# The stops of GpSimd ahead of every second gather in the first mix pass are taken out

### Which function is being tuned?

```python
xn = _layernorm(x)                                   # x: 6250 x 256
# gnn: 200000 edges sorted by dst, 32 relations made of 8 bases
weight = jnp.einsum('rb,bio->rio', w_comp, bases)
xw = jnp.einsum('ni,rio->nro', xn, weight)
gnn = relu(segment_sum(xw[src, rel_type] * norm, dst))
# mix: linear attention with 8 heads over all nodes, two layer norms, an MLP
KV = jnp.einsum('nshd,nshv->nhdv', K, v)             # first pass over the nodes
mix = ...                                            # second pass, needs KV whole
x = x + gnn + mix
# 8 experts, three matrices each, weighted by a softmax over the nodes' mean
x = x + ffn(_layernorm(x))
```

### What does the change do?

The first 16 iterations take the loop that has no stop, which now covers iterations 0 to 35. From iteration 36 on, the stops stay, and only their count begins at zero there. `steps`, which both versions call, does the clearing and the wait only if it is given a third argument.

```diff
-CALM_END, LIGHT_END = 16, 36
+LIGHT_END = 36
...
-            with pool.Fori(0, CALM_END // SETS) as i:
+            with pool.Fori(0, LIGHT_END // SETS) as i:
                 for u in range(SETS):
-                    steps(SETS * i + u, u, SETS * i + u)
-            with pool.Fori(0, (LIGHT_END - CALM_END) // SETS) as i:
-                for u in range(SETS):
-                    steps(SETS * i + CALM_END + u, u)
+                    steps(SETS * i + u, u)
             with pool.Fori(0, (ITERS - LIGHT_END) // SETS) as i:
                 for u in range(SETS):
-                    steps(SETS * i + LIGHT_END + u, u, SETS * i + CALM_END + u)
+                    steps(SETS * i + LIGHT_END + u, u, SETS * i + u)
             for it in range(ITERS - ITERS % SETS, ITERS):
-                steps(it, it % SETS, it - LIGHT_END + CALM_END)
+                steps(it, it % SETS, it - LIGHT_END)
```

### What did one profiled run look like?

How to read it: one execution, slowest core, us unless ns; L and a number is a source line. 1 busy time by engine, 2 the same in 40 slices (tenths; PEclk the granted TensorE clock), 3 DMA queues, 4 the chain that set the end, 5 groups by cost and what they waited for, 6 DMA issues and landing times.

```text
span 3578.6 us, 63058 instructions
## 1 busy us (share of the span) xinstructions
PE 2997.0 (84%) x17948; PEld 2635.9 (74%) x17948; DVE 2233.9 (62%) x5862; ACT 999.4 (28%) x1702; POOL 2080.4 (58%) x2827
## 2 busy tenths in 40 slices
PE   0588986565769999899998999999898999989888
PEld 0477775455658878788787888888787888878767
DVE  5566656455556766767676666666676666666622
ACT  1422321001103333322333323233332333323244
POOL 1465666666556666666666666666666666666500
PEclk9999998777979999999999999999999999999999
DMA  7788887766668888787878878787887877878743
GB/s 177 251 284 283 278 269 237 202 187 207 198 200 267 254 254 252 247 255 242 259 243 260 255 237 265 232 258 251 249 264 233 262 244 249 248 248 252 230 129 127
DMA packets 638149, 853.39 MB, mean 238 GB/s; under 512 B 63579, under 2 KB 515497, under 8 KB 637607
## 3 DMA queue, kind: packets, MB, share of 16 engines
q1 hardware_dynamic: 495087, 536.50, 46.4%
q0 software_dynamic: 95776, 262.27, 25.6%
q10 hardware_dynamic: 46872, 50.02, 4.2%
HBM read 542.52 MB, written 314.58 MB: 240 GB/s over the span
## 4 chain that ended last, share of the span: by engine, by line
PE 57%; issue 13%; DVE 8%; DMA 6%; POOL 5%; another core or an unknown queue 4%; ACTq 3%; ACT 2%; POOLq 0%; DVEq 0%; SPq 0%; PEld 0%; PEldq 0%
PE PS L1843 56%; DMA steps<-normed_nodes,steps 6%; POOL steps L798 4%; DVE steps L1428 3%; DVE h_low L1091 1%; PE PS L1913 1%; DVE steps L1382 1%; ACTq L819 1%; DVE feed L1091 0%; ACT h_high L989 0%; ACT feed L990 0%; DVE feed L1757 0%; ACTq L1024 0%; POOL hold L796 0%
## 5 line engine op out<-in xcount | busy, mean ns | idle before, releaser
L798 POOL DMA_INDIRECT steps<-normed_nodes,steps x1968 | 1961.4, 997 | 1148.9 <-issue 532.2
L1428 DVE SCALAR_TENSOR_TENSOR steps<-steps,PS 128x256 f32<-128x256 f32 x1968 | 943.4, 479 | 885.9 <-PE PS L1843 486.3
L1843 PE MATMUL PS<-steps 128*128 128x128 f32 x7872 | 1203.5, 291 | 289.5 <-issue 132.3
L1843 PEld LDWEIGHTS PS<-steps 128*128 128x128 f32 x7872 | 1108.2, 204 | 394.9 <-issue 284.3
L1843 PE MATMUL PS<-bases_s,feed 128*128 128x256 f32 x1568 | 369.8, 379 | 1.6 <-issue 1.6
L990 ACT ACTIVATE feed<-PS,bnc 128x512 f32<-128x512 f32 (+1 forms) x416 | 307.7, 751 | 171.7 <-PE PS L1843 136.3
L1382 DVE TENSOR_TENSOR steps<-steps 128x512 f32<-128x512 f32 x495 | 330.2, 688 | 4.3
L1843 PEld LDWEIGHTS PS<-bases_s,feed 128*128 128x128 f32 x1568 | 286.8, 190 | 36.4 <-issue 2.1
L989 ACT ACTIVATE h_high<-PS,bnc 128x512 fp32r<-128x512 f32 (+1 forms) x208 | 156.6, 753 | 554.8 <-issue 281.7
L1843 PE MATMUL PS<-w_one,feed 128*128 128x256 f32 (+1 forms) x980 | 299.0, 438 | 2.2 <-issue 2.2
L1843 PE MATMUL PS<-h_high,split_in 128*128 128x512 f32 (+1 forms) x832 | 250.3, 425 | 9.8 <-ACT feed L990 9.8
(11 more groups left out here) (230 smaller groups left out, 2975.7 us busy)
## 6 DMA issues: line engine op xcount, KB each, us to landing
step_sums<-steps SPq DMA_DIRECT2D x492, 512.0 KB
split_in<-expert_split SPq DMA_DIRECT2D x104, 1024.0 KB
feed<-step_sums SPq DMA_DIRECT2D x392, 128.0 KB
steps<-step_types SPq DMA_DIRECT2D x126, 256.0 KB
steps<-normed_nodes,steps POOLq DMA_INDIRECT x1968
w_zero<-in_L_ffn_Wo_dram SPq DMA_DIRECT2D x52, 256.0 KB
w_one<-in_L_ffn_Wo_dram SPq DMA_DIRECT2D x52, 256.0 KB
mixbuf<-mix_hidden SPq DMA_DIRECT2D x50, 256.0 KB
```

The source lines that it names most:

```text
L798: pool.indirect_dma_start(out=ring[:, k, :], out_offset=None, in_=xnD, in_offset=bass.IndirectOffsetOnAxis(ap=idxc[:, u, k:k + 1], axis=0) ...
L1428: dve.scalar_tensor_tensor(acc[:, k % ACCR, :], acc[:, (k - 1) % ACCR, :], keepc[:, k:k + 1], PS[:, a:a + C], ALU.mult, ALU.add).then_inc( ...
L1843: return pe.matmul(o, a, b, start=start, stop=stop)
```

### How fast was the old version?

| what | before |
|---|---|
| median of 3 runs | 3583.84 us |
| profiled execution | 3580.36 us |
| span of the core in the profile | 3578.6 us |
| TensorE busy | 2997.0 us (84%) |
| VectorE busy | 2233.9 us (62%) |
| GpSimd busy | 2080.4 us (58%) |
| ScalarE busy | 999.4 us (28%) |
| all gathers (L798) | 1968 of 997 ns mean |
| DMA, mean over the span | 238 GB/s |

### What happened to the run time?

Faster: a run takes 1.7% less time than it did.

| | before | after |
|---|---|---|
| median of 10 runs | 3573.42 us | 3512.93 us |
| lowest to highest | 3559.29 to 3584.02 us | 3494.07 to 3520.72 us |
| span in the profile | 3578.6 us | 3519.9 us |

The kernel became faster, by a ratio of 0.9828 with a 95% interval of 0.9805 to 0.9852, some 60 us. That is more than the 47 us in which TensorE was idle in the whole stretch that the change touches, so at least 13 us have to come from elsewhere. One run of the kernel before that stood beside the experiments took 11068 us at a granted clock of 0.53; it is left out of every figure here. The page of after first, its span, its busy times and the queue that loads instructions (loads, MB, share of the DMA engines).

A forecast was written before the change was run, and what follows sets the result against it. It held that no single engine was free to speed up, with TensorE and DMA nearly full from 152 to 560 us. 5 to 10 us gained, less a few for contention: 3583.84 - 4, about 3580 us, range 3555 to 3612 us.

The forecast's parts named there:

- the stretch from 152 to 560 us: Stretch the change acts on: no single engine free to speed up, TensorE busy 361.35 of 408 us, DMA engines at 0.88.
- The stops as slack: From 152 to 560 us, stops cost GpSimd about 77 us over 256 gathers, mostly out of its own slack.
- TensorE could win 5 to 10 us: From 152 to 560 us: 5 to 10 us back from earlier rows; TensorE waits 10.7 us for gathered rows.
- a few for contention: From 152 to 560 us: a few microseconds lost as denser gathers meet the pass's loads and stores on busy DMA engines.
- The way to the other side: First pass: unspaced gathers delay step-sum stores, costing some 30 us, about 3614 us; slower by over 1% given 0.13.

### Why was the prediction wrong, and where it was right?

**The main cause.** The gain is made by the place of unchanged code. GpSimd's loop over iterations 36 to 119 has 294 instructions, and its program is loaded in blocks of 8 KB. Before, the loop touched four blocks and was loaded again in each of its passes, with 10.0 loads on the instruction queue to a pass against 5.0 after, where it touches three. A return took 3.65 us from the last gather to the next on average, against 1.88 us after. The change made the code ahead of the loop shorter by 296 instructions, and that moved it. With all stops kept and only 85 increments that never run put ahead of the late loop (87 instructions with their branch), so that it touches three blocks, the kernel took 3521.63 us against 3576.02 us of the kernel before beside it (ratio 0.9855, 0.9827 to 0.9882); the change itself had a ratio of 0.9828. With the first pass as changed and the late loop moved to four blocks, it took 3554.21 us (0.9933).

The Trainium skill, in "Runtime: NRT & Kernel Launch", section "Instruction fetch mechanics", says that instructions are prefetched in order only, and that a taken branch to a target outside the window held "forces a DMA fetch of the target page before execution can continue". By that rule a loop longer than what is held pays at each return, and the traces agree: with the long returns a load began 2.8 to 3.3 us ahead of the gather, and the queue's loads in 1000 us fell from 91 to 47 after the change. The page gives blocks of 16 KiB; GpSimd's loads here were of 8.2 KB (2.19 MB in 267 loads), and its loop was kept where it touched three of them.

**The step that failed.** The prediction summed up the stretch from 152 to 560 us alone and put all that follows at nothing, without a reason. That left out 49 of 60 us: iterations 36 to 119 took 2223.7 us before and 2174.4 us after. By the trace, 20 x (3.65 - 1.88) = 35 us of this are the returns. The fifth gather of a pass also came 0.33 us later, some 7 us in all, and some 7 us more are spread over the second half of the passes. Three other runs with a four-block loop and returns of 3.68 to 3.78 us did not have the delay at the fifth gather and took 2203 to 2209 us for the same iterations, 28 to 35 us more than after; so the returns explain some 28 to 35 of the 49 us, and what caused the rest in the place that before has is open. The returns reach the time nearly whole: in a run in which they took 6.68 us, 20 x (6.68 - 1.88) = 96 us more than after, iterations 36 to 119 took 2262.9 us, 89 us more. GpSimd has little slack there: gathers with and without a stop ahead start 1.85 and 1.25 us after the last, 1.55 on average, so that 16 need 24.8 us, and an iteration took 2223.7 / 84 = 26.5 us.

**The stops as slack.** It was said that what the stops cost GpSimd was mostly its own slack, and that TensorE could win 5 to 10 us in the first pass, less a few for contention, 4 us in all. The slack is borne out: what GpSimd waited for TensorE from 150 to 560 us rose from 59.1 to 104.0 us.

```profile
POOL steps L798 <- PE PS L1840: 104.0, 61, 4.4
```

The first pass ended 6.2 us earlier. The size is near by luck, from two larger effects that were not seen: the first loop's three returns had cost 24.2 us together, 7 to 8.7 us each, and cost 5.6 us after, where the shorter loop without stops has taken their place (in three runs with all stops kept, in which that loop touched three blocks instead of four, iteration 16 ended 14 to 20 us earlier), and the missing stops lost about 11 us at the start. So by themselves the stops did not cost time here: iteration 16 ended at 598.6 to 604.3 us in those three runs, and at 610.3 to 615.2 us in all four without stops. With the stops and both loops in three blocks the kernel took 3507.89 us, a ratio of 0.9795 against the 0.9828 of the change; these intervals overlap a little, so that the stops' worth of some 12 us rests on the traces, where iteration 0 ended at 167.3 us with and 178.7 us without them.

**The way to the other side.** The prediction named unspaced gathers that delay the stores of the step sums, for which VectorE would wait, as the strongest way to a slower kernel, worth 30 us over the first pass. There is a loss, at a third of that size and at the start, but the runs do not show it on this way. VectorE's first accumulation started at 151.7 us after the change and at 142.4 us before, though the last product of TensorE's second step, for which it waits, had started at 141.7 and 141.9 us; it was released as TensorE's count of finished steps rose at 151.70 us. Why the count rose so late is open. The first store of step sums was issued only after this accumulation (158.7 us against 146.1 us), so its delay is a consequence and not the cause, and with it that the two hardware queues moved 0.90 MB from 131 to 160 us, against 3.36 MB in a run with stops.

**The range.** Its lower bound, 3555 us, was 42 us above the time. It allowed for 29 us of gain, all of it in the first pass; the 49 us won behind that pass lay outside of what was summed. On the other side, the 3614 us named for the slower way lay 2 us above the range's own end of 3612 us, and less than 1% above the time, so that the chance of 0.13 for a kernel slower by over 1% had no worked price behind it.

### What carries over to other kernels?

Where an edit changes the length of an engine's program, its unchanged loops move too: compare the loads on the instruction queue and the gap at each loop's return, iteration by iteration, before the edit itself is credited or blamed. A loop of an engine with little slack should be placed or cut so that its returns need no loads, and a comparison of a small edit should be repeated with a few never-run instructions ahead of the loop. Here padding alone, with the better places for both loops, came out at a ratio of 0.9795, beside 0.9828 for the change; the intervals overlap a little.

### What did the runs show of the hardware that was not expected?

- A loop of GpSimd of 294 instructions was kept between its passes if it touched three blocks of 128, and loaded again if it touched four, with 10.0 loads on the instruction queue per pass in place of 5.0. 20 increments that never ran, with their branch, raised the return from 3.65 to 6.68 us and the kernel from 3573.49 to 3615.64 us.
- With one to three instructions of the loop ahead of the block's edge, a return took 6.3 to 6.7 us, with two loads in a row that began 2.5 to 4.3 us apart.
- Where GpSimd's first gathers started 1.25 us apart, VectorE's first accumulation started 10.0 us after the last product of TensorE's second step (141.7 to 151.7 us); with a stop at every second gather, in the kernel before, 0.5 us after (141.9 to 142.4 us). The DMA engines were not busier without the stops (a mean share of 0.37 from 145 to 160 us, against 0.85), so what caused it is open.
